# A mixture of experts with its gate and up products computed the other way round: weights stationary, gathered rows moving

## The chip, the cores and the metric

One Trainium2 chip; the kernel runs on 1 of its cores. The metric is device time in microseconds (us) from one launch to its end. The kernel before took 2917.57 us (median of 3 runs, 2916.97 to 2921.46). Engines are named as in the profile: PE is the matrix engine (PEld its loading of stationary operands), ACT the scalar engine, DVE the vector engine, POOL the GpSimd engine, SP the engine that issues the plain DMAs.

## The reference, cut to what matters

Four residual layers follow each other on x of shape (4, 512, 512): a state-space mixer, a mixture of experts, causal attention, a low-rank mixture. The change is in the second:

```python
scores = softmax(x2d @ wg_router.T)                  # 2048 tokens, 32 experts
topk_w, topk_idx = top_k(scores, 6)                  # weights then divided by their sum
C = 2 * (T * 6 // 32)                                # 768 places per expert, in order of arrival
xe[e, place] = x2d[token]                            # gathered rows of each expert
g, u = xe @ w_gate[e], xe @ w_up[e]                  # (rows, 512) @ (512, 352)
ye = (silu(g) * u) @ w_down[e]                       # (rows, 352) @ (352, 512)
y[token] += topk_w * ye[e, place]                    # plus a shared expert on all tokens
```

All is in float32. How many rows an expert has depends on the data. With the inputs that the reference sets up, the 32 sorted counts computed from it begin 478, 449, 421, and the 19th (from which on the experts are given fewest rows) is 383.

## The kernel before, in words

`program` runs one stage after the other with a barrier between: `mamba`, `router`, `experts`, a second `experts` that is skipped unless an expert has more rows than the first pass takes, `attention`, `low_rank`. `router` also runs the shared expert, stores the normalised rows and the residual in DRAM (`xn_rows`, `x_rows`), scatters each expert's list of tokens and weights into `slots`, and (`rank`) orders the experts by their number of rows.

`experts` handles two experts per round, the even one with q = 0 and the odd one with q = 1, in 16 rounds. In the first 9 rounds each expert has 4 tiles of 128 rows, in the last 7 it has 3: 18 x 4 + 14 x 3 = 114 tiles. Every factor is split in two float32r parts (high and low), and each product is three matmuls: high by high, high by low, low by high. The engines have written-out programs that run in order and meet at semaphores:

- POOL, for each expert r: read the list of tokens, gather its 3 or 4 tiles of rows by indirect DMA into `xg` (L1205), then add the results of expert r - 2 to `x_rows` by indirect DMA, tile by tile as `y_ready` allows (L1183 to L1189), then copy the weights `ws` (L1212). `xg` and the results `yo` have two buffers, one for each q.
- PE, for each tile n: turn the next tile's 4 chunks of 128 x 128 (`turn`, L1355); gate and up (`wide`, `product`): the row chunk is the stationary operand, 352 weight columns move, 4 chunks x 3 matmuls each; between gate and up, turn the hidden rows of the tile before in 3 chunks (`turn_hidden`, L1378); then the down product of the tile before (`down`): 3 x 3 matmuls with 512 columns moving. The first turn of the next expert therefore stands in an expert's last tile.
- ACT: rounds to the high parts (`x_high`, `h_high`, and `split` for weights), computes silu (`gate`), and scales results by the routing weight into `yo` (`output`, L1249). DVE: the low parts and silu(g) * u (`hidden`).
- SP: lists and weights of the next experts, and the stores of attention weights that the same stage splits on the side.

The line that sets POOL's order is this part of its `one_round`:

```python
for k in range(c):
    eng.indirect_dma_start(xg[:, q, k, :], None, dr["xn"], ...)   # gather of expert (i, q)
if not at_begin(i):
    add_rows(i - 1, s, q, chain)                                   # results of expert (i - 1, q)
```

Of the kernel before, what the change touches and what calls it, by code (L numbers as in the profile page):

```python
# [17 lines left out]
ALU = mybir.AluOpType  # L18
# [24 lines left out]
COMMON, LONG = 4, 18  # L43
# [555 lines left out]
def router(nc, io, xs, cst, tbl, zi, order, most, scattered, dr):  # L599

    with ExitStack() as ctx:
# [159 lines left out]
        def _(eng):  # L761
# [98 lines left out]
            def rank(chain):  # L860
# [12 lines left out]
                chain.done(eng.tensor_tensor(full, pairs[:, LONG, :], tot[:, 0, :], ALU.mult))  # L873
# [3 lines left out]
                chain.done(eng.tensor_reduce(mx[0:1, 0, 0:1], tot[:, 0, :], AX_X, ALU.max))  # L877
                chain.done(eng.tensor_reduce(mx[0:1, 1, 0:1], full, AX_X, ALU.add))
                chain.done(eng.scalar_tensor_tensor(mx[0:1, 2, 0:1], mx[0:1, 1, 0:1], float(P), mx[0:1, 0, 0:1],
                                                    ALU.add, ALU.max))  # L880
# [128 lines left out]
def experts(nc, io, cst, zi, order, dr, name, parts, most=None, also=False):  # L1009


    with ExitStack() as ctx:
# [6 lines left out]
        CT = CAP // P  # L1019
        WIDE = max(c for _, c, _ in parts)  # L1020
        BOUNDS = [(sum(r for r, _, _ in parts[:j]), sum(r for r, _, _ in parts[:j + 1])) for j in range(len(parts))]
        ROUNDS = BOUNDS[-1][1]

        def tiles(i, s):

            if isinstance(i, int):
                return sum(2 * c * max(min(i, hi) - lo, 0) for (lo, hi), (_, c, _) in zip(BOUNDS, parts))
            lo, c = BOUNDS[s][0], parts[s][1]
            return i * (2 * c) + (tiles(lo, s) - 2 * c * lo)
# [7 lines left out]
        def count(i, s):  # L1037
            if isinstance(i, int):
                return next((c for (lo, hi), (_, c, _) in zip(BOUNDS, parts) if lo <= i < hi), 0)
            return parts[s][1]  # L1040

# [4 lines left out]
        def place(i, s, n):  # L1046

            if n < 0:
                i, n = i - 1, n + 2 * count(i - 1, s)
            elif n >= 2 * count(i, s):  # L1050
                i, n = i + 1, n - 2 * count(i, s)
            return i, n // count(i, s), n % count(i, s)
# [13 lines left out]
        xg = sb("xg", [P, 2, WIDE, D])  # L1066
        x_hi = sb("x_hi", [P, 2, D], F32R)
        x_lo = sb("x_lo", [P, 2, D], F32R)
        sg = sb("sg", [P, 2, F])
        h = sb("h", [P, 2, MF * P])  # L1070
        h_hi = sb("h_hi", [P, MF * P], F32R)
        h_lo = sb("h_lo", [P, MF * P], F32R)
        yo = sb("yo", [P, 2, WIDE, D])
# [13 lines left out]
        hT_ps, h_hi_ready, h_lo_ready = sem("hT_ps"), sem("h_hi_ready"), sem("h_lo_ready")  # L1087
# [13 lines left out]
        def if_reached(eng):  # L1101
            if most is None:
                return nullcontext()
            return eng.If(eng.value_load(most, min_val=0, max_val=TOKENS + P) > COMMON * P)
# [16 lines left out]
        def split_at(n, c):  # L1121

            return [j for j in range(3) if min(j, c - 1) == n % c]
# [4 lines left out]
        def _(eng):  # L1128
# [12 lines left out]
            def load_expert(i, s, q):  # L1141
                c, r, first = count(i, s), i * 2 + q, parts[s][2]
# [3 lines left out]
                eng.dma_start(idx[:, q, 0:c, :], dr["slots"][0:SLOTS, :].rearrange("(r p) o -> p r o", p=P)  # L1146
                              [:, bass.ds(e * CT + first, c), :], allow_slow_non_contiguous=True).then_inc(idx_ld[q], 16)
# [30 lines left out]
        def _(eng):  # L1178
            def add_rows(i, s, q, chain):


                for c in range(count(i, s)):
                    eng.wait_ge(y_ready, tiles(i, s) + (q * count(i, s) + c + 1))  # L1183
                    if c == 0:
                        after(eng, y_added[1 - q], half_tiles(i + q, s) * 16)
                        after(eng, y_added[q], half_tiles(i, s) * 16)
                    chain.done(eng.tensor_tensor(idxa[:, q, c:c + 1], idxs[:, c:c + 1], zi[:, 0:1], ALU.add))  # L1187
                    eng.indirect_dma_start(dr["x"], bass.IndirectOffsetOnAxis(ap=idxa[:, q, c:c + 1], axis=0),  # L1188
                                           yo[:, q, c, :], None, compute_op=ALU.add).then_inc(y_added[q], 16)  # L1189
# [4 lines left out]
            def one_round(i, s):  # L1194
                chain = Steps(eng, pstep)
                c = count(i, s)
                for q in range(2):
                    eng.wait_ge(idx_ld[q], i * 16 + 16)
# [16 lines left out]
            with if_reached(eng):  # L1215
                chain = Steps(eng, pstep)
                chain.done(eng.memset(none[:, :], 0.0))
                chain.done(eng.memset(idxp[:, :, :], 0))
                chain.clear()
# [9 lines left out]
        def _(eng):  # L1229
            def split(j, r, q, free):  # L1230
                eng.wait_ge(w_ld[j], (r + 1) * (32 if j == 2 else 16))
# [4 lines left out]
            def x_high(t, n):  # L1236
                eng.wait_ge(xT_ps, t + 1)

                after(eng, u_ps, t - 1)
                eng.activation(x_hi[:, n % 2, :], ps[:, 0, :], ACT.Copy).then_inc(x_hi_ready, 1)  # L1240

            def output(i, s, n):
                t = tiles(i, s) + n
                r, q, c = place(i, s, n)
                eng.wait_ge(y_ps, t + 1)
                if c == 0:
                    eng.wait_ge(ws_ready, r * 2 + q + 1)
                    after(eng, y_added[q], half_tiles(r, s) * 16)
                eng.activation(yo[:, q, c, :], ps[:, 6 + n % 2, :], ACT.Copy, scale=ws[:, q, c:c + 1]).then_inc(y_ready, 1)  # L1249

            def h_high(t):
                eng.wait_ge(hT_ps, t + 1)

                after(eng, y_ps, t)
                eng.activation(h_hi[:, :], ps[:, 1, 0:MF * P], ACT.Copy).then_inc(h_hi_ready, 1)  # L1255

            def gate(t, n):
                eng.wait_ge(g_ps, t + 1)

                after(eng, h_ready, t - 1)  # L1260
                eng.activation(sg[:, n % 2, :], ps[:, 2 + 2 * (n % 2), 0:F], ACT.Silu).then_inc(sg_ready, 1)

            def one_round(i, s):
                c = count(i, s)
                for n in range(2 * c):
                    t, q = tiles(i, s) + n, n // c
                    if not (at_end(i) and n == 2 * c - 1):
                        x_high(t + 1, n + 1)
                    if not (at_begin(i) and n < 2):
                        output(i, s, n - 2)  # L1270
                    if not (at_begin(i) and n < 1):
                        h_high(t - 1)
                    gate(t, n)
                    if not (at_end(i) and q == 1):
                        for j in split_at(n, c):
                            split(j, i * 2 + q + 1, (q + 1) % 2, tiles(i, s) + q * c)
                    if also and n == c - 1:
                        eng.wait_ge(a_ld, i * 16 + 16)
                        after(eng, a_stored, i * 32)
                        eng.activation(a_hi[:, :], a_raw[:, :], ACT.Copy).then_inc(a_hi_ready, 1)  # L1280

            with if_reached(eng):
                for j in range(3):
                    split(j, 0, 0, 0)
                x_high(0, 0)
                rounds(eng, one_round)
                end, s = ROUNDS - 1, len(parts) - 1
                c = count(end, s)
                output(end, s, 2 * c - 2)
                h_high(tiles(end, s) + 2 * c - 1)  # L1290
                output(end, s, 2 * c - 1)

        @block.vector
        def _(eng):
            def split(j, r, q):
# [1069 lines left out]
```

## Time and profile before

| what | value |
|---|---|
| median of 3 runs | 2917.57 us |
| profiled execution, its own time | 2922.16 us |
| its span, first to last instruction | 2920.1 us |
| PE busy over the span | 2707.2 us, 93% |
| DVE, ACT, POOL busy | 1552.2, 1188.1, 789.6 us |
| mean granted PE clock | 0.962 |
| expert stage, first to last PE instruction | 1052.59 to 1825.33 us |

Busy time of PE is the union of its matmuls, which overlap: a matmul's duration is longer than the time from its start to the next one's. What a matmul costs in a dense stretch is read from start to start. A time in brackets behind a row of the timeline is how long the engine had stood, and what ended that.

### The profile page before, as it was taken

The numbers are of one execution on the slowest core, as the hardware profiler recorded it, in microseconds if no ns is written. First come the engines' busy times: TensorE is split into PE (matmuls) and PEld (weight loads), VectorE is DVE, ScalarE is ACT, GpSimd is POOL, SyncE is SP. The second block draws the span as 40 slices with busy tenths as digits, with TensorE's granted clock in tenths as the row PEclk, the third lists the DMA queues.
The fourth block names the chain that finished last, engine by engine and source line by source line (L and its number), as shares of the span: only waits on it lengthen the run. The fifth ranks groups of instructions, "written<-read, shape, count | busy, mean of one in ns | idle before, by whom it ended". The sixth has DMA issues, their size and how long they took to land. (4 is left out here: it accounts for less than half of the span.)

```text
span 2920.1 us, 38987 instructions
## 1 busy us (share of the span) xinstructions
PE 2707.2 (93%) x13730; PEld 2093.1 (72%) x13730; DVE 1552.2 (53%) x2878; ACT 1188.1 (41%) x2345; POOL 789.6 (27%) x837
## 2 busy tenths in 40 slices
PE   7899998999699969999999999599999999999798
PEld 4665646656577759999999999477777777777454
DVE  5565656645544434444445554366666566666432
ACT  4333243332222134444445554355555455555211
POOL 0432414234044434444444543111111011110000
PEclk9999999999699989999999999799999999999899
DMA  5000000000200067777778886722322322320000
GB/s 211 1 1 1 1 0 0 0 1 1 75 29 29 30 179 211 197 177 211 196 179 228 243 227 164 240 85 102 116 73 102 107 83 102 116 73 30 30 29 29
DMA packets 139181, 285.11 MB, mean 98 GB/s; under 512 B 29580, under 2 KB 46732, under 8 KB 138988
## 3 DMA queue, kind: packets, MB, share of 16 engines
q1 hardware_dynamic: 108300, 219.17, 22.3%
q0 software_dynamic: 28608, 59.89, 10.4%
q10 hardware_dynamic: 2128, 4.19, 0.4%
q8 instruction: 81, 1.33, 0.2%
q14 instruction: 64, 0.52, 0.1%
HBM read 219.68 MB, written 66.88 MB: 98 GB/s over the span
## 5 line engine op out<-in xcount | busy, mean ns | idle before, releaser
L1361 PE MATMUL e_ps<-e_w_hi,e_x_hi 128*128 128x352 f32 x912 | 314.7, 345 | 0.0
L1362 PE MATMUL e_ps<-e_w_lo,e_x_hi 128*128 128x352 f32 x912 | 297.0, 326 | 0.0
L1363 PE MATMUL e_ps<-e_w_hi,e_x_lo 128*128 128x352 f32 x912 | 295.7, 324 | 0.0
L1668 ACT ACTIVATE t_pr<-t_ps,t_nb,t_rs 128x128 f32<-128x128 f32 (+3 forms) x256 | 156.8, 616 | 261.0 <-DVE t_nb L1785 260.9
L1188 POOL DMA_INDIRECT x_rows<-e_yo,e_idxa x114 | 182.7, 1603 | 32.2 <-POOL e_idxa L1187 32.2
L1919 PE MATMUL t_ps<-t_w_hi,t_x_hi 128*128 128x512 f32 (+1 forms) x512 | 181.9, 355 | 7.0 <-ACT t_qr L1633 5.4
L1979 PE MATMUL t_ps<-t_kT,t_qT 128*128 128x512 f32 (+3 forms) x512 | 177.4, 445 | 2.9 <-issue 2.9
L1240 ACT ACTIVATE e_x_hi<-e_ps 128x512 fp32r<-128x512 f32 x114 | 68.1, 597 | 267.8 <-PE e_ps L1355 267.8
L1361 PEld LDWEIGHTS e_ps<-e_w_hi,e_x_hi 128*128 128x128 f32 x912 | 173.6, 190 | 0.0
L1921 PE MATMUL t_ps<-t_w_hi,t_x_lo 128*128 128x512 f32 (+1 forms) x512 | 173.5, 339 | 0.0
L1920 PE MATMUL t_ps<-t_w_lo,t_x_hi 128*128 128x512 f32 (+1 forms) x512 | 173.4, 339 | 0.0
L509 PE MATMUL a_ps<-a_xnT,a_w_in 128*128 128x512 f32 x384 | 173.4, 615 | 0.0
L1362 PEld LDWEIGHTS e_ps<-e_w_lo,e_x_hi 128*128 128x128 f32 x912 | 173.2, 190 | 0.0
L1363 PEld LDWEIGHTS e_ps<-e_w_hi,e_x_lo 128*128 128x128 f32 x912 | 172.2, 189 | 0.0
L1307 DVE TENSOR_TENSOR e_h_lo<-e_ps,e_h_hi 128x384 fp32r<-128x384 f32 x114 | 63.6, 558 | 166.2 <-ACT e_h_hi L1255 166.2
L1302 DVE TENSOR_TENSOR e_x_lo<-e_ps,e_x_hi 128x512 fp32r<-128x512 f32 x114 | 78.8, 691 | 122.6 <-ACT e_x_hi L1240 122.6
L509 PEld LDWEIGHTS a_ps<-a_xnT,a_w_in 128*128 128x128 f32 x384 | 75.7, 198 | 94.5 <-issue 94.5
L1805 DVE TENSOR_TENSOR t_pT_lo<-t_ps,t_pT_hi 128x512 fp32r<-128x512 f32 (+1 forms) x176 | 112.3, 638 | 52.3 <-ACT t_pT_hi L1678 52.0
L381 DVE SCALAR_TENSOR_TENSOR a_acc<-a_raw,a_cw,a_acc 128x512 f32<-128x512 f32 x144 | 119.7, 841 | 33.4 <-ACT a_acc L286 30.0
L1582 POOL TENSOR_TENSOR t_ssq<-t_ssq,t_eps 128x4 f32<-128x4 f32 x64 | 12.7, 199 | 459.7 <-DVE t_ssq L1772 459.7
L1361 PE MATMUL e_ps<-e_w_hi,e_h_hi 128*128 128x512 f32 x342 | 134.9, 394 | 1.4 <-DVE e_h_lo L1307 1.4
L1363 PE MATMUL e_ps<-e_w_hi,e_h_lo 128*128 128x512 f32 x342 | 135.3, 395 | 0.0
(311 smaller groups left out, 6743.8 us busy)
## 6 DMA issues: line engine op xcount, KB each, us to landing
t_w_hi<-att_hi SPq DMA_DIRECT2D x32, 1024.0 KB, 5.2
t_w_lo<-att_lo SPq DMA_DIRECT2D x32, 1024.0 KB, 7.5
e_raw_g<-in_w_gate SPq DMA_DIRECT2D x32, 704.0 KB, 4.1
e_raw_u<-in_w_up SPq DMA_DIRECT2D x32, 704.0 KB, 4.2
e_raw_d<-in_w_down SPq DMA_DIRECT2D x32, 512.0 KB, 4.2
e_a_raw<-in_w_att SPq DMA_DIRECT2D x16, 640.0 KB, 10.8
att_hi<-e_a_hi SPq DMA_DIRECT2D x16, 640.0 KB, 6.5
att_lo<-e_a_lo SPq DMA_DIRECT2D x16, 640.0 KB, 8.7
```

What stands on the lines that cost most here:

```text
L381: ins = eng.scalar_tensor_tensor(acc[:, m % 2, :], raw[:, m % 2, k:k + SEQ], cw[:, m, k:k + 1], acc[:, m % 2, :], ALU.mult, ALU.add)
L509: mm = eng.matmul(ps[:, 2 + m % 4, :], w_in[:, k, c0:c0 + P], xnT[:, k, :], start=(k == 0), stop=(k == KD - 1))
L1188: eng.indirect_dma_start(dr["x"], bass.IndirectOffsetOnAxis(ap=idxa[:, q, c:c + 1], axis=0), yo[:, q, c, :], None, compute_op=ALU.add).the ...
L1361: eng.matmul(out, hi, w_hi[w][:, q, k, :], start=(k == 0), stop=False)
L1362: eng.matmul(out, hi, w_lo[w][:, q, k, :], start=False, stop=False)
L1363: mm = eng.matmul(out, lo, w_hi[w][:, q, k, :], start=False, stop=(k == ks - 1))
L1668: ins = eng.activation(pr[:, (g * NU + u) % PRS, k * w:(k + 1) * w], ps[:, (g * NU + u) % 2, k * w:(k + 1) * w], ACT.Exp, bias=nb[:, c:c + 1],
L1805: eng.tensor_tensor(pT_lo[at].rearrange("p j h n -> p h j n"), ps[:, 2 + (g * NU + u) % 2, 0:nh * (i + 1) * P].rearrange("p (h j n) -> p h ...
L1919: eng.matmul(out, xh, wh, start=(k == 0), stop=False)
L1920: eng.matmul(out, xh, wl, start=False, stop=False)
L1921: mm = eng.matmul(out, xl, wh, start=False, stop=(k == ks - 1))
L1979: eng.matmul(ps[:, bank, k * w:(k + 1) * w], qT[:, par, h, chunk(i)], kT[:, par, 0:w], start=True, stop=False)
```

## The change

The gate and up weights become the stationary operand, 128, 128 and 96 of their 352 columns at a time (m = 0, 1, 2), and all rows of an expert move past them in one matmul: 512, 448 or 384 columns. The products come out with hidden units on partitions, which is how `down` needs them, so `turn_hidden` goes. To have all rows of an expert at hand, the four turns of the next expert, the down products of the expert before and the three wide steps are interleaved by a small table, `BETWEEN`: T is a turn of the next expert's tile c, D a down product of the last expert's tile c, and the list of m stands ahead of wide step m. Experts are divided 2 with 512 rows, 16 with 448, 14 with 384; the second pass runs if an expert has more than that. `xg` and `yo` lie in the residual's SBUF buffer `xs`, which is free here, since the residual was stored in DRAM and `attention` loads it again. The list of tokens comes in two DMAs, since the last tile can have 64 rows.

```diff
-COMMON, LONG = 4, 18
+PARTS = ((1, 512), (8, 448), (7, 384))
...
-        xg = sb("xg", [P, 2, WIDE, D])
-        x_hi = sb("x_hi", [P, 2, D], F32R)
...
+        xg = xs[:, 0:2 * WIDE, :].rearrange("p (q c) d -> p q c d", q=2)
+        yo = xs[:, 2 * WIDE:4 * WIDE, :].rearrange("p (q c) d -> p q c d", q=2)
+        x_hi = sb("x_hi", [P, 2, KD, NW], F32R)
...
+        BETWEEN = {0: [("T", 0)], 1: [("D", 0), ("T", 1), ("D", 1)], 2: [("T", 2), ("D", 2), ("T", 3)], 3: [("D", 3)]}
...
+            def wide(i, s, q, m):
+                k, M_, N = q * MF + m, hidden_rows(m), rows(i, s)
+                if m == 0:
+                    eng.wait_ge(x_lo_ready, tiles(i, s) + (q + 1) * count(i, s))
+                after(eng, h_ready, i * (2 * MF) + (k - 1))
+                at = slice(m * P, m * P + M_)
+                for j in range(2):
+                    if m == 0:
+                        eng.wait_ge(lo_ready[j], i * 2 + q + 1)
+                    out = ps[0:M_, 2 + 2 * (k % 2) + j, 0:N]
+                    for d in range(KD):
+                        eng.matmul(out, w_hi[j][:, q, d, at], x_hi[:, q, d, 0:N], start=(d == 0), stop=False)
+                        eng.matmul(out, w_hi[j][:, q, d, at], x_lo[:, q, d, 0:N], start=False, stop=False)
+                        mm = eng.matmul(out, w_lo[j][:, q, d, at], x_hi[:, q, d, 0:N], start=False, stop=(d == KD - 1))
...
-            def turn_hidden(t, n):
...
+                for m in range(MF):
+                    M_ = hidden_rows(m)
+                    eng.matmul(out, h_hi[0:M_, q, m, at], w_hi[2][0:M_, q, m, :], start=(m == 0), stop=False)
...
+            def one_expert(i, s, q):
+                begin, end = at_begin(i) and q == 0, at_end(i) and q == 1
+                for m in range(MF + 1):
+                    for what, c in BETWEEN[m]:
+                        if what == "T" and not end and c < count(following(i, s, q)[0], s):
+                            turn(following(i, s, q)[0], s, following(i, s, q)[1], c)
+                        if what == "D" and not begin and c < count(before(i, s, q)[0], s):
+                            down(before(i, s, q)[0], s, before(i, s, q)[1], c)
+                    if m < MF:
+                        wide(i, s, q, m)
```

The order on PE before, in the loop over rounds, at the last tile of a pair's first expert (`e_xg` is the gathered rows, `e_xg_ld1` the semaphore of the second expert's gathers, `e_h` the hidden rows, `e_y_ready` counts results taken by ACT):

```order
L1361 MATMUL e_ps<-e_w_hi,e_h_hi 128x512 [waits e_y_ready,e_h_lo_ready]
...
L1099 REGISTER_ALU [waits e_xg_ld1]
L1355 MATMUL e_ps<-cst,e_xg 128x128 [waits e_x_lo_ready]
L1355 MATMUL e_ps<-cst,e_xg 128x128 x3
L1361 MATMUL e_ps<-e_w_hi,e_x_hi 128x352 [waits e_h_ready,e_x_lo_ready]
...
L1378 MATMUL e_ps<-cst,e_h 128x128 [waits e_h_lo_ready,e_h_ready]
L1378 MATMUL e_ps<-cst,e_h 128x128 x2
...
L1361 MATMUL e_ps<-e_w_hi,e_x_hi 128x352 [waits e_lo_ready0]
```

The turn that waits for the next expert's gathers stands in this expert's last tile, three tiles behind the down product of the expert before.

The order on PE now, where one expert ends and the next begins (`xs` is where the gathered rows lie, L1433 the down product of the expert before, L1417 the wide step):

```order
L1433 MATMUL e_ps<-e_w_hi,e_h_hi 128x512 [waits e_y_ready]
...
L1401 MATMUL e_ps<-cst,xs 128x128 [waits e_x_lo_ready]
...
L1417 MATMUL e_ps<-e_x_hi,e_w_hi 96x448 [waits e_h_ready]
...
L1433 MATMUL e_ps<-e_w_hi,e_h_hi 128x512 [waits e_y_ready]
...
L1401 MATMUL e_ps<-cst,xs 128x128 [waits e_x_lo_ready,e_xg_ld0]
L1401 MATMUL e_ps<-cst,xs 128x128 x3
L1417 MATMUL e_ps<-e_x_hi,e_w_hi 128x448 [waits e_lo_ready0,e_h_ready,e_x_lo_ready]
```

The last down product of one expert and the first turn of another, which waits for gathers, are neighbours, and the turn stands ahead of the expert's first wide step.

The order on POOL now, in a round (`e_xT_ps` counts turned tiles, `e_idx_ld` the lists, L1229 the gathers, L1212 the addition of results):

```order
L1216 TENSOR_TENSOR e_idxs<-e_idxp,zi 128x4 [waits e_xT_ps,e_idx_ld0]
L1227 TENSOR_TENSOR e_idxp<-e_idx,zi 128x4 [waits e_pstep]
L1229 DMA xs<-xn_rows,e_idxp 128x512 [waits e_pstep]
L1229 DMA xs<-xn_rows,e_idxp 128x512 x3
L1211 TENSOR_TENSOR e_idxa<-e_idxs,zi 128x1 [waits e_y_ready]
L1212 DMA x_rows<-xs,e_idxa 2816x512 [waits e_pstep]
...
L1236 TENSOR_TENSOR e_ws<-e_idx,e_none 128x4 [waits e_y_ready]
L1216 TENSOR_TENSOR e_idxs<-e_idxp,zi 128x4 [waits e_xT_ps,e_idx_ld1]
```

Gathers of an expert, additions of the expert two before, then the next expert's gathers: this sequence is the one of before.


## Rows read from the trace of the kernel before

**Rows 1.** Busy time by windows, expert stage: busy us (instructions) per engine, granted clock, DMA.

```profile
1100.00:1500.00 400.00, 400.00 (x2381) 371.84 (x2380) 186.30 (x230) 185.83 (x289) 185.05 (x223) 1.00 0.77 197
1540.00:1800.00 260.00, 260.00 (x1551) 242.03 (x1550) 136.88 (x162) 136.71 (x202) 121.93 (x152) 1.00 0.84 227
```

**Rows 2.** Who PE waited for, whole run: us in total, times, longest.

```profile
PE e_ps L1355 <- DMA e_xg<-xn_rows,e_idxp: 23.1, 1, 23.1
```

**Rows 3.** Timeline of PE, one tile: start us, duration us, instruction, count.

```profile
1499.85 0.33 PE L1361 MATMUL e_ps<-e_w_hi,e_x_hi 128*128 128x352 f32 x1
...
1501.30 0.49 PE L1378 MATMUL e_ps<-cst,e_h 128*128 128x128 f32 x3
...
1501.79 0.33 PE L1362 MATMUL e_ps<-e_w_lo,e_x_hi 128*128 128x352 f32 x1
...
1503.57 0.39 PE L1361 MATMUL e_ps<-e_w_hi,e_h_hi 128*128 128x512 f32 x1
...
1505.66 0.60 PE L1355 MATMUL e_ps<-cst,e_xg 128*128 128x128 f32 x4
...
1506.26 0.32 PE L1362 MATMUL e_ps<-e_w_lo,e_x_hi 128*128 128x352 f32 x1
```

**Rows 4.** Timeline, the expert stage's last result.

```profile
1824.93 0.40 PE L1363 MATMUL e_ps<-e_w_hi,e_h_lo 128*128 128x512 f32 x1
...
1826.60 1.55 POOL L1188 DMA_INDIRECT x_rows<-e_yo,e_idxa  x1 [0.28 <-POOL e_idxa L1187]
```

**Rows 5.** Timeline of POOL, an addition with its three gathers right behind it.

```profile
1729.77 1.57 POOL L1188 DMA_INDIRECT x_rows<-e_yo,e_idxa  x1 [0.28 <-POOL e_idxa L1187]
...
1732.27 1.02 POOL L1205 DMA_INDIRECT e_xg<-xn_rows,e_idxp  x1 [0.28 <-POOL e_idxp L1203]
...
1735.51 0.94 POOL L1205 DMA_INDIRECT e_xg<-xn_rows,e_idxp  x1 [0.30 <-issue]
```

**Rows 6.** Timeline of POOL, the stage's first and fourth gather; the second expert's fourth.

```profile
1042.93 1.01 POOL L1205 DMA_INDIRECT e_xg<-xn_rows,e_idxp  x1 [0.28 <-POOL e_idxp L1203]
...
1046.76 2.35 POOL L1205 DMA_INDIRECT e_xg<-xn_rows,e_idxp  x1 [0.30 <-issue]
...
1056.78 0.95 POOL L1205 DMA_INDIRECT e_xg<-xn_rows,e_idxp  x1 [0.30 <-issue]
```

**Rows 7.** Timeline of PE: a stand in the first stage; the expert stage's start.

```profile
76.26 1.97 PE L521 MATMUL a_ps<-cst,a_xc 128*128 128x128 f32 x8 [8.15 <-ACT a_xB L299]
...
1052.59 1.11 PE L1355 MATMUL e_ps<-cst,e_xg 128*128 128x128 f32 x4 [23.07 <-DMA e_xg<-xn_rows,e_idxp]
...
1055.88 0.64 PE L1361 MATMUL e_ps<-e_w_hi,e_x_hi 128*128 128x352 f32 x1
...
1061.01 0.32 PE L1363 MATMUL e_ps<-e_w_hi,e_x_lo 128*128 128x352 f32 x1
```

**Rows 8.** The gathers' line (L1205), all 114.

```profile
DMA to landing us min/median/max: 3.4/3.8/7.3
```

**Rows 9.** Windows around two stalls of PE, columns as in rows 1.

```profile
76.00:85.00 9.00, 7.91 (x16) 4.11 (x17) 0.00 (x0) 1.88 (x4) 4.04 (x4) 0.51 0.00 0
...
1052.50:1061.00 8.50, 7.00 (x25) 6.60 (x26) 3.11 (x3) 2.52 (x5) 4.51 (x5) 0.50 1.00 355
```

**Rows 10.** Timeline of PE, the shared expert's down product.

```profile
1018.81 0.40 PE L988 MATMUL r_ps<-r_w_lo,r_h_hi 128*128 128x512 f32 x1
...
1019.37 0.50 PE L987 MATMUL r_ps<-r_w_hi,r_h_hi 64*128 64x512 f32 x1
...
1020.26 0.50 PE L987 MATMUL r_ps<-r_w_hi,r_h_hi 128*128 128x512 f32 x1
...
1020.84 0.40 PE L989 MATMUL r_ps<-r_w_hi,r_h_lo 128*128 128x512 f32 x1
```

**Rows 11.** Timeline of DVE, the end of the ranking.

```profile
1016.46 0.17 DVE L877 TENSOR_REDUCE r_mx<-r_tot 1x1 f32<-1x32 f32 x1
...
1017.13 0.67 DVE L903 TENSOR_TENSOR xs<-xs,r_ps 128x512 f32<-128x512 f32 x1
```

More of the change, by code:

```diff
@@ L1006, in router, with experts @@
         clear_semaphores(nc, sems)
-def experts(nc, io, cst, zi, order, dr, name, parts, most=None, also=False):
+def experts(nc, io, xs, cst, zi, order, dr, name, parts, most=None, also=False):
     with ExitStack() as ctx:
@@ L1257, in gate, with x_high @@
[L1257 to L1261, printed above, removed]
-            def one_round(i, s):
[L1264 to L1280, printed above, removed]
+            def x_high(i, s, q, c):
+                n = q * count(i, s) + c
+                R = rows(i, s, c)
+                eng.wait_ge(xT_ps, tiles(i, s) + (n + 1))
+                after(eng, u_ps, (i * 2 + q - 1) * MF)
+                eng.activation(x_hi[:, q, :, c * P:c * P + R],
+                               ps[:, n % 2, :].rearrange("p (k n) -> p k n", k=KD)[:, :, 0:R], ACT.Copy).then_inc(x_hi_ready, 1)
@@ L1289, in _, with split @@
-                output(end, s, 2 * c - 2)
-                h_high(tiles(end, s) + 2 * c - 1)
-                output(end, s, 2 * c - 1)
+                for c in range(count(end, s)):
+                    output(end, s, 1, c)
         @block.vector
         def _(eng):
-            def split(j, r, q):
-                eng.wait_ge(hi_ready[j], r + 1)
+            def split(j, i, q):
+                eng.wait_ge(hi_ready[j], i * 2 + q + 1)
                 eng.tensor_tensor(w_lo[j][:, q, :, :], raw[j][:, :, :], w_hi[j][:, q, :, :].bitcast(F32), ALU.subtract)\
@@ new lines, in down @@
+            def down(i, s, q, c):
+                n = q * count(i, s) + c
+                R = rows(i, s, c)
+                if c == 0:
+                    eng.wait_ge(lo_ready[2], i * 2 + q + 1)
+                    eng.wait_ge(h_lo_ready, (i * 2 + q) * MF + MF)
+                after(eng, y_ready, tiles(i, s) + (n - 1))
+                out, at = ps[0:R, 6 + n % 2, :], slice(c * P, c * P + R)
+                for m in range(MF):
+                    M_ = hidden_rows(m)
+                    eng.matmul(out, h_hi[0:M_, q, m, at], w_hi[2][0:M_, q, m, :], start=(m == 0), stop=False)
+                    eng.matmul(out, h_hi[0:M_, q, m, at], w_lo[2][0:M_, q, m, :], start=False, stop=False)
+                    mm = eng.matmul(out, h_lo[0:M_, q, m, at], w_hi[2][0:M_, q, m, :], start=False, stop=(m == MF - 1))
+                mm.then_inc(y_ps, 1)
@@ new lines, in one_expert @@
+            def one_expert(i, s, q):
+                begin, end = at_begin(i) and q == 0, at_end(i) and q == 1
+                for m in range(MF + 1):
+                    for what, c in BETWEEN[m]:
+                        if what == "T" and not end and c < count(following(i, s, q)[0], s):
+                            turn(following(i, s, q)[0], s, following(i, s, q)[1], c)
+                        if what == "D" and not begin and c < count(before(i, s, q)[0], s):
+                            down(before(i, s, q)[0], s, before(i, s, q)[1], c)
+                    if m < MF:
+                        wide(i, s, q, m)
@@ L1408, in _ @@
+            def one_round(i, s):
+                one_expert(i, s, 0)
+                one_expert(i, s, 1)
             with if_reached(eng):
-                turn(0, 0, 0)
+                for c in range(count(0, 0)):
+                    turn(0, 0, 0, c)
                 rounds(eng, one_round)
                 end, s = ROUNDS - 1, len(parts) - 1
-                n = 2 * count(end, s) - 1
-                turn_hidden(tiles(end, s) + n, n)
-                down(end, s, n)
+                for c in range(count(end, s)):
+                    down(end, s, 1, c)
```

265 lines of the change are left out of this document (133 added, 132 removed).

## The prediction

> **What bounds the kernel now.** I read the windows of the expert stage first. PE is busy in all of 400 and all of 260 us at a granted clock of 1.00, while ACT, DVE and POOL stay under 53% [rows 1]. The list of waits says the same: PE stood once for a gather, 23.1 us, at the stage's start [rows 2]. So the stage goes at PE's pace, and every change of PE's work there counts in full, as does every new time in which PE stands. The timeline of one tile gives the prices [rows 3]. Wide matmuls of 352 columns start (1501.30 - 1499.85) / 9 = 0.161 us apart, 0.000457 per column. The group of three hidden turns costs 1501.79 - 1501.30 - 0.161 = 0.33. The nine down matmuls cost 1505.66 - 1503.57 = 2.09, so 0.232 each, 0.000454 per column. The four turns of rows cost 1506.26 - 1505.66 - 0.161 = 0.44.
>
> **PE's own work.** There are 114 tiles before and after (72 + 42). The hidden turns go: 114 x 0.33 = -37.6. Wide columns were 114 x 24 x 352 = 963,072; now each expert has 3 steps x 24 matmuls = 72, so 2 x 72 x 512 + 16 x 72 x 448 + 14 x 72 x 384 = 976,896. That is 13,824 more at 0.000457: +6.3. Down products and turns of rows keep their counts. By these terms alone the stage would be 31 us shorter.
>
> **The order, and a loop that closes.** POOL keeps its order: gathers of expert r, additions of r - 2, gathers of r + 1. Only the last addition lets the next gathers out. Before, the turn that waits for r + 1's gathers stands in expert r's last tile, behind the whole of the tiles before it, and PE didn't wait there [rows 2]. Now `BETWEEN` puts D3 of r - 2 as the last thing in phase r - 1 (D2, in front of the third wide step, for experts of three tiles), and T0 of r + 1 first in phase r, ahead of wide step 0. T0 needs the gathers, the gathers stand on POOL behind the addition of D3, and PE executes in order: between D3 and T0 it has nothing else. It stands for the whole chain, once an expert, from r = 2 to r = 30: 29 times.
>
> The chain, link by link. From the start of a down product's last matmul to the start of its addition: 1826.60 - 1824.93 = 1.67, less 0.23 for the matmul itself, 1.44 [rows 4]. From an addition's start to the first gather behind it: 1732.27 - 1729.77 = 2.50 [rows 5]. From the first of four gathers to PE's turn: 1052.59 - 1042.93 = 9.66 [rows 6, 7]. The last of these is issued 1046.76 - 1042.93 = 3.83 after the first, so 5.83 of it is landing. With three gathers behind an addition the last is issued 1735.51 - 1732.27 = 3.24 after the first [rows 5]; with the same landing 9.07. Landing is 3.8 at the median and 7.3 at most [rows 8]. I take 5.83, between these, since here the gathers come out right behind additions and not, as mostly before, alone; 3.8 and 7.3 are the ends.
>
> - r - 2 of 4 tiles, r + 1 of 4: 1.44 + 2.50 + 9.66 = 13.60, 15 times (r - 2 = 0 to 14).
> - r - 2 of 4 tiles, r + 1 of 3: 1.44 + 2.50 + 9.07 = 13.01, 3 times (15 to 17).
> - both of 3: the third wide step lies between D2 and T0 and covers 24 x 384 x 0.000457 = 4.2, so 8.8, 11 times (18 to 28).
>
> Together 204 + 39 + 97 = +340. With landing at 3.8 it is 29 x 2.03 = 59 less, with 7.3 it is 43 more.
>
> **The clock behind a stall.** After PE had stood 8.15 us in the first stage and 23.07 us at the expert stage's start [rows 7], the granted clock was 0.51 and 0.50 in the 9 and 8.5 us that followed [rows 9], the lower of the two levels (1.2 GHz); in the expert stage's long windows it is 1.00 [rows 1]. What this costs: 17 wide steps from 1055.88 to 1061.01 took 5.13 instead of 17 x 0.161 = 2.74, so 2.4 lost; the four turns took 1.11 instead of 0.60, 0.5 lost [rows 3, 7]. Each stall of 9 to 14 us lies between those two rows, so 2.9 each: 29 x 2.9 = +84. Ends: nothing, and half of 8.5, 4.25 each (+123). The Trainium skill (TensorE: Matmul & The Clock Gate, section HAM oscillation) says that a kernel whose matmuls wait for data in every pass of a loop falls to the low clock in every pass and not once. Both rows agree; by that rule the 84 is due in full, and were the clock lost only at the first stall, 81 of it would go.
>
> **The start.** T0 of expert 1 now stands in phase 0 ahead of wide step 0, and waits for expert 1's gathers. The fourth is issued at 1056.78 [rows 6] and lands 3.8 to 7.3 later [rows 8], at 1060.6 to 1064.1; the first wide matmul started at 1055.88 [rows 7], or some 1.3 later with three more groups of turns ahead of it. So +3 to +8; I take +6.
>
> **What I cost at nothing.** The ranking has some seven more small DVE operations; three of its kind take 1017.13 - 1016.46 = 0.67, so 1.5 us more. The first residual addition behind them ends at 1017.80, and PE's third result tile begins at 1020.26, 2.46 later [rows 10, 11]: covered by 0.9; without it at most 1.5. The rows' new place costs no copy, since the residual goes to DRAM and back already. The second list DMA lands a phase before its use. DVE and ACT process about as many columns as before in longer instructions and have half their time free [rows 1]; without that margin PE would wait for each expert's last step, but the stalls give them more time, not less. One cost is open: the third contraction step of `down` now has 96 rows where it had 128 with zeros. The nearest row is the shared expert's 64-row step: seven matmul intervals from 1018.81 to 1020.84 took 2.03 where 7 x 0.232 is 1.63, so 0.40 lost around a change to 64 rows and back [rows 10]. If 96 rows do the same it is 114 x 0.4 = +45.6; the other end is 0 (a gain is excluded: the columns that move stay 512). I take 0 and keep 45.6. The Trainium skill (TensorEngine Tiling (Array Packing), sections Available Configurations and Key Properties) names row tilings of 128, 64 and 32 and says that switching between them drains TensorE; by it a 96-row matmul, in none of the smaller, would run as 128 and cost 0, and only if it did count as a switch the 45.6.
>
> **The sum.** +340 + 84 - 37.6 + 6.3 + 6 = +399. The profiled execution took 2922.2, so 3321; the median of the runs is 4.6 lower: 3316. Low end: landing 3.8, no clock loss, start +3: 281 - 31 + 3 = +253, 3170. High end: landing 7.3, clock 4.25, start +8 and the 96-row loss: 383 + 123 - 31 + 8 + 46 = +529, 3446.
>
> **Rivals.**
> - Loop without clock loss: the clock holds over stalls of 9 to 14 us. The list above without 84: 3232. Against it both stands in [rows 7, 9]; for it only that no stall in the expert stage itself was seen behind a warmed PE.
> - Loop and 96-row loss: 3316 + 46 = 3362. For it the 64-row step; against it that only 64 was seen.
> - The loop doesn't close, and the kernel is faster. This holds if gathers of r + 1 leave POOL before D3's addition does, which is the point that decides: then T0 finds its rows, and -37.6 + 6.3 + 6 = -25 gives 2892. For it: before, PE waited for gathers only once. Against it: POOL's sequence in the new order, in which the gathers stand behind the addition that waits for D3.
> - The second pass runs: an expert has more rows than its part takes. The counts of the reference's inputs, 478, 449, 421 at the head and 383 at rank 18, stay within 512, 448 and 384, the last by one row. It would take the places behind these, 2 x 256 + 16 x 320 + 14 x 384 = 11,008 rows against the 13,568 of the first pass, so about 0.81 of a stage that PE now fills for 773 us: +626, 3942.
>
> **Chances.** Loop with clock loss 0.72, its own range 3255 to 3400 (landing 3.8 to 7.3 at 2.9 for the clock); loop without clock loss 0.10; with the 96-row loss 0.10; loop open 0.05; the rest, the second pass among them, 0.03, all slower but for 0.01 within 0.2%, which is about what a measurement of this kernel can tell from no change. So faster 0.05, same 0.01, slower 0.94. The range 3200 to 3420 takes in all three cases with the loop closed, and leaves out the open loop and the far ends of both bounds.
>
> **What would show it.** Right: PE waits for the gathers' landing some 29 times more, 13 to 14 us each in the first part and about 9 in the second, in front of the turn at the head of each expert; PE is busy about 70% of the stage (826 of 1172 us); windows behind each stall show a clock near 0.5; the hidden turns are gone and the wide step's matmuls start 448 x 0.000457 = 0.205 apart. Wrong: PE still at 100% in the stage (the loop is open), clock 1.00 right behind stalls (the 84 falls), or down products whose 96-row steps lie wider apart than 0.232 (the 45.6 is due).

## The result, and the profile after

The changed kernel took 3292.51 us (median of 4 runs, 3289.38 to 3293.59), the kernel before 2917.27 beside it: a ratio of 1.1279, 95% interval 1.1261 to 1.1297. Forecast were 3316 and a range of 3200 to 3420. The profiled execution's span went from 2920.1 to 3290.6 us.

Read the expert stage first, as before. This is the windows view of the changed kernel over the stretch that [rows 1] showed, and over the whole stage (columns as there):

```profile
1100.00:1500.00 400.00, 251.10 (x1142) 208.62 (x1140) 107.20 (x125) 115.84 (x162) 129.77 (x145) 0.79 0.47 125
...
1050.70:2193.80 1143.10, 805.27 (x3786) 692.77 (x3786) 356.36 (x416) 377.99 (x529) 362.36 (x429) 0.83 0.50 135
```

PE, busy in all of those 400 us before, is busy in 251, and the clock's mean is 0.79. The list of waits of PE, which answers to [rows 2], names the cause in its first line (us in total, times, longest):

```profile
PE e_ps L1401 <- DMA xs<-xn_rows,e_idxp: 358.4, 31, 23.1
```

Of the 31 waits one is the old one at the stage's head (23.1 us) and one belongs to the start; 29 are the forecast stands, one an expert. The stage's 3786 matmuls are those of one pass (32 x 72 wide, 114 x 9 down, 114 x 4 turns), so the second pass, one of the rivals, did not run. The timeline of the changed kernel shows a short one (results and gathers of three tiles). Columns are start us, duration us, engine and line, tile; in brackets how long the engine had stood and what ended it:

```profile
1850.68 0.69 ACT L1278 ACTIVATE xs<-e_ps,e_ws 128x512 f32<-128x512 f32 x1 [0.87 <-PE e_ps L1435]
...
1851.91 1.57 POOL L1212 DMA_INDIRECT x_rows<-xs,e_idxa  x1 [0.28 <-POOL e_idxa L1211]
1852.94 0.76 POOL L1236 TENSOR_TENSOR e_ws<-e_idx,e_none 128x3 f32<-128x3 f32 x1
1853.10 0.76 POOL L1216 TENSOR_TENSOR e_idxs<-e_idxp,zi 128x4 uint32<-128x4 uint32 x1
1853.94 0.20 POOL L1227 TENSOR_TENSOR e_idxp<-e_idx,zi 128x3 uint32<-128x3 uint32 x1
1854.41 1.02 POOL L1229 DMA_INDIRECT xs<-xn_rows,e_idxp  x1 [0.28 <-POOL e_idxp L1227]
...
1857.00 0.94 POOL L1229 DMA_INDIRECT xs<-xn_rows,e_idxp  x1 [0.30 <-issue]
...
1860.81 0.90 PE L1401 MATMUL e_ps<-cst,xs 128*128 128x128 f32 x3 [6.00 <-DMA xs<-xn_rows,e_idxp]
```

Follow it down: a result scaled by ACT, its addition issued at 1851.91, the weights and twice the list copied, the first gather at 1854.41, 2.50 us behind the addition as in [rows 5], the third at 1857.00, and 3.81 us later the turn. PE stood 6.00 of this; the rest lay beside the third wide step. A stand with four tiles, in which everything lies open:

```profile
1150.05 0.40 PE L1435 MATMUL e_ps<-e_w_hi,e_h_lo 96*128 96x512 f32 x1
...
1151.71 1.56 POOL L1212 DMA_INDIRECT x_rows<-xs,e_idxa  x1 [0.28 <-POOL e_idxa L1211]
1152.75 1.64 POOL L1236 TENSOR_TENSOR e_ws<-e_idx,e_none 128x4 f32<-128x4 f32 x1
1154.35 1.43 POOL L1216 TENSOR_TENSOR e_idxs<-e_idxp,zi 128x4 uint32<-128x4 uint32 x1
1155.86 0.20 POOL L1227 TENSOR_TENSOR e_idxp<-e_idx,zi 128x4 uint32<-128x4 uint32 x1
1156.33 1.03 POOL L1229 DMA_INDIRECT xs<-xn_rows,e_idxp  x1 [0.28 <-POOL e_idxp L1227]
...
1160.19 0.95 POOL L1229 DMA_INDIRECT xs<-xn_rows,e_idxp  x1 [0.30 <-issue]
...
1163.70 1.12 PE L1401 MATMUL e_ps<-cst,xs 128*128 128x128 f32 x4 [13.26 <-DMA xs<-xn_rows,e_idxp]
```

And the next one, which is longer by 3.4 us. Rows of SP (SPq) are DMAs that it issues:

```profile
1190.37 0.40 PE L1435 MATMUL e_ps<-e_w_hi,e_h_lo 96*64 96x512 f32 x1
...
1192.03 1.44 POOL L1212 DMA_INDIRECT x_rows<-xs,e_idxa  x1 [0.28 <-POOL e_idxa L1211]
...
1194.86 0.33 SPq L1158 DMA_DIRECT2D e_raw_d<-in_w_down  x1
...
1195.38 0.33 SPq L1159 DMA_DIRECT2D e_raw_d<-in_w_rest  x1
1195.40 1.02 POOL L1229 DMA_INDIRECT xs<-xn_rows,e_idxp  x1 [0.28 <-POOL e_idxp L1227]
1195.76 0.42 SPq L1179 DMA_DIRECT2D att_hi<-e_a_hi  x1
1196.23 0.42 SPq L1180 DMA_DIRECT2D att_lo<-e_a_lo  x1
1196.70 1.29 SPq L1188 DMA_DIRECT2D e_a_raw<-in_w_att  x1
...
1199.26 0.94 POOL L1229 DMA_INDIRECT xs<-xn_rows,e_idxp  x1 [0.30 <-issue]
...
1207.43 1.11 PE L1401 MATMUL e_ps<-cst,xs 128*128 128x128 f32 x4 [16.67 <-DMA xs<-xn_rows,e_idxp]
```

The chain of instructions is the same, but the fourth gather now takes from 1199.26 to 1207.43 to reach PE, 8.17 us, where in the stand before it took 3.51 (1160.19 to 1163.70). In between SP had issued the next down weights and the attention part's two stores and load. This happens once a round, at every second stand. The 18 stands in which a result of four tiles ends the chain come to 266.1 us, the 11 short ones to 66.1: 332.2 together. Below, the long stands are the nine of these 18 beside which SP issues the attention part, the even stands the other nine, and the short stands the 11.

The clock behind a stand, windows of the changed kernel (each pair: the first us behind a stand, then the rest of the phase):

```profile
1163.70:1168.20 4.50, 4.50 (x14) 4.12 (x15) 0.69 (x1) 0.60 (x1) 0.00 (x0) 0.50 0.00 0
1168.20:1190.80 22.60, 22.56 (x111) 18.43 (x110) 8.34 (x11) 9.21 (x14) 5.69 (x6) 1.00 0.45 99
1207.40:1211.90 4.50, 4.47 (x14) 4.09 (x15) 0.69 (x1) 0.60 (x1) 0.00 (x0) 0.50 0.00 0
1211.90:1234.80 22.90, 22.89 (x112) 18.69 (x110) 8.33 (x11) 9.21 (x14) 5.82 (x6) 0.98 0.41 98
1860.80:1864.40 3.60, 3.59 (x13) 3.60 (x14) 0.69 (x1) 0.60 (x1) 0.00 (x0) 0.50 0.90 313
1864.40:1883.00 18.60, 18.56 (x100) 16.63 (x98) 6.53 (x8) 8.09 (x12) 6.56 (x10) 0.99 0.65 184
```

The granted clock is 0.50 in the first 3.6 to 4.5 us, the 1.2 GHz level, after stands of 13.26, 16.67 and 6.00 us, and 0.98 to 1.00 after that. Over all 29 stands the time at the low level behind a stand is 2.9 to 6.0 us, 4.7 on average. So the clock comes back sooner than at the stage's start in [rows 9].

### The profile page after: what moved, and what is told of

Same layout as the page of the kernel before. It is cut to its first block and busy times, and to the rows that moved or that the text cites. A ratio compares the mean times of both kernels' runs of the same rounds, so it can differ in the third digit from the quotient of the medians.

```text
span 3290.6 us, 37404 instructions
## 1 busy us (share of the span) xinstructions
PE 2743.2 (83%) x12956; PEld 2070.6 (63%) x12956; DVE 1537.1 (47%) x2848; ACT 1194.9 (36%) x2309; POOL 798.1 (24%) x838
## 5 line engine op out<-in xcount | busy, mean ns | idle before, releaser
L1401 PE MATMUL e_ps<-cst,xs 128*128 128x128 f32 x456 | 85.2, 320 | 359.0 <-DMA xs<-xn_rows,e_idxp 358.4
L1401 PEld LDWEIGHTS e_ps<-cst,xs 128*128 128x128 f32 x456 | 64.5, 164 | 381.0 <-issue 248.8
L1417 PE MATMUL e_ps<-e_x_hi,e_w_hi 128*128 128x448 f32 (+4 forms) x768 | 301.9, 393 | 0.0
L1418 PE MATMUL e_ps<-e_x_lo,e_w_hi 128*128 128x448 f32 (+4 forms) x768 | 293.0, 382 | 0.0
L1419 PE MATMUL e_ps<-e_x_hi,e_w_lo 128*128 128x448 f32 (+4 forms) x768 | 292.0, 380 | 0.0
L1352 DVE TENSOR_TENSOR e_h<-e_sg,e_ps 128x448 f32<-128x448 f32 (+5 forms) x96 | 57.1, 595 | 415.0 <-PE e_ps L1419 258.1
L1212 POOL DMA_INDIRECT x_rows<-xs,e_idxa x114 | 178.0, 1561 | 34.9 <-POOL e_idxa L1211 33.7
L1417 PEld LDWEIGHTS e_ps<-e_x_hi,e_w_hi 128*128 128x128 f32 (+1 forms) x768 | 156.0, 203 | 15.2
L1418 PEld LDWEIGHTS e_ps<-e_x_lo,e_w_hi 128*128 128x128 f32 (+1 forms) x768 | 154.8, 202 | 15.9
L1419 PEld LDWEIGHTS e_ps<-e_x_hi,e_w_lo 128*128 128x128 f32 (+1 forms) x768 | 152.3, 198 | 15.1
L1433 PE MATMUL e_ps<-e_w_hi,e_h_hi 128*128 128x512 f32 x342 | 139.9, 409 | 1.9 <-issue 1.9
```

The lines of the kernel that those rows point to most:

```text
L1401: mm = eng.transpose(ps[:, n % 2, chunk(k)], xg[:, q, c, chunk(k)], ident)
L1417: eng.matmul(out, w_hi[j][:, q, d, at], x_hi[:, q, d, 0:N], start=(d == 0), stop=False)
L1418: eng.matmul(out, w_hi[j][:, q, d, at], x_lo[:, q, d, 0:N], start=False, stop=False)
L1419: mm = eng.matmul(out, w_lo[j][:, q, d, at], x_hi[:, q, d, 0:N], start=False, stop=(d == KD - 1))
L1433: eng.matmul(out, h_hi[0:M_, q, m, at], w_hi[2][0:M_, q, m, :], start=(m == 0), stop=False)
```

## The experiments

All of them start from the changed kernel; each edit is told against it.

**Gathers first on POOL.** If the loop is what costs, opening it on POOL must give the time back and show the shorter PE work. The lists of two experts are kept apart (`idxs` gets a place for each q), so that the gathers can go ahead of the additions; the very first gather goes ahead of the loop:

```diff
-        idxs = sb("idxs", [P, WIDE], U32)
+        idxs = sb("idxs", [P, 2, WIDE], U32)
...
             def one_round(i, s):
+                gather(i, s, 1, chain)
+                if not at_begin(i): add_rows(i - 1, s, 0, chain)
+                weights(i, s, 0)
+                if not at_end(i): gather(i + 1, s, 0, chain)
+                if not at_begin(i): add_rows(i - 1, s, 1, chain)
+                weights(i, s, 1)
```

> POOL issues the gathers of expert r + 1 ahead of the additions of r - 2 (lists of two experts kept apart, nothing else changed). Loop theory: the 29 stands of PE in front of an expert's first turn (335 us in the changed kernel's trace) and the low clock behind them (63 us, worked out from the lengths of the phases) go, and the shorter PE work is left: the stage falls from 1143 to about 747 us, the time to about 2891 us (2885 to 2897), faster than the kernel before; granted clock 1.00 throughout the stage. Rival, transfers: the gathers are slow because of what else the DMA engines move at an expert's end, and the order on POOL matters little; then the stands stay for the most part and the time is over 3200. Rival, lists: POOL waits for the next list of tokens instead, and some stands stay, 2900 to 3000.

Measured: 2925.14 us (10 runs), ratio to before 1.0015, interval 1.0004 to 1.0026. 367 of the 375 us that the change had cost are back, so the rival of slow transfers is out as a main cause. But 2891 was expected: the rest is what the rival of the lists had described. Its list of PE's waits, and a piece of its timeline:

```profile
PE e_ps L1411 <- DMA xs<-xn_rows,e_idxp: 45.3, 10, 23.2
```

```profile
1555.03 0.33 SPq L1158 DMA_DIRECT2D e_raw_d<-in_w_down  x1
...
1556.87 1.26 SPq L1188 DMA_DIRECT2D e_a_raw<-in_w_att  x1
...
1559.92 0.40 SPq L1167 DMA_DIRECT2D e_idx<-slots  x1
...
1566.78 0.54 POOL L1216 TENSOR_TENSOR e_idxs<-e_idxp,zi 128x4 uint32<-128x4 uint32 x1 [11.93 <-DMA e_idx<-slots]
```

POOL is free early now and stands 11.93 us for the list of tokens, which SP issued at 1559.92 behind down weights and attention part, and which took until 1566.6 to arrive. In five phases of the three-tile part this left PE standing 3.0 to 3.8 us, 17.1 in all, with the low clock behind each.

**Lists early on SP.** The same, with the list of the next expert issued ahead of the down weights:

```diff
                 for j, part in enumerate((load_gate, load_up, load_down)):
+                    if j == 2 and not (at_end(i) and q == 1):
+                        load_list(following(i, s, q)[0], s, following(i, s, q)[1])
```

> Gathers first on POOL, and the list of the next expert's tokens loaded on SP ahead of the down weights and the attention part instead of behind both. Theory, what was left in the first such kernel (2925) are five stands of 3 to 4 us in which POOL had waited for the list (17 us), and the low clock behind them (12 us): both go, 2895 (2888 to 2900), and the stage is bounded by PE as it was before, with 31 us less work: faster than before by 0.8%. Rival, the gathers in those phases are late for another reason (POOL's own operations, transfers): 2915 to 2925.

Measured: 2895.47 us, ratio 0.9924, interval 0.9907 to 0.9940. The five stands are gone: PE waits for gathers twice, both at the stage's start.

**The same with the turn late and D3 early**, with the order table of "T0 late as well" below:

> As the kernel with early lists, and the next expert's first turn behind the first wide step and D3 ahead of the third, as in the table tried before. Theory: the 3 us of the stage's start go too and nothing else changes, since PE is busy throughout: 2891 (2885 to 2897). Rival: the later turns leave ACT and DVE too little time before the next wide step, and PE waits for them: over 2900.

Measured: 2889.62 us, ratio 0.9906, interval 0.9889 to 0.9922. This beats both kernels. Its waits and its windows, over the stretch of [rows 1] and the whole stage:

```profile
PE e_ps L1420 <- DMA xs<-xn_rows,e_idxp: 24.4, 1, 24.4
```

```profile
1100.00:1500.00 400.00, 400.00 (x2003) 336.03 (x2002) 183.60 (x216) 196.56 (x282) 212.63 (x241) 1.00 0.75 205
...
1051.70:1790.30 738.60, 734.56 (x3786) 635.89 (x3786) 354.43 (x416) 370.75 (x529) 376.78 (x428) 1.00 0.74 209
```

PE is busy in 734.56 of 738.6 us at clock 1.00, with the same 3786 matmuls as the changed kernel, which needed 805.27 for them. This gives the two terms that can't be read from one trace: the clock cost 805.27 - 734.56 = 70.7 us, and PE's own work, 769.90 us busy between 1052.5 and 1825.5 in the kernel before (4560 matmuls), fell by 35.3. The order on PE differs a little between the two kernels of the first subtraction; against the kernel with early lists, which has the changed kernel's order on PE and is busy for 736.39 us, the terms are 68.9 and 33.5. A third reading agrees: the clock that is lost behind the 29 stands, (1 - granted clock) times the length, adds up to 68 us.

**Filling the stand.** Is it the standing that costs the clock? PE multiplies something that nobody reads while it would stand; waits and order stay:

```diff
+                if not at_begin(i) and not end:
+                    fill(i, s, q, 28 if <three tiles> else 56)      # condition shortened; unused matmuls, N = rows of the expert
                 for m in range(MF + 1):
```

> While PE stands it multiplies something that nobody reads: 56 matmuls of 448 columns (11.5 us) in front of the turn where the stand is 12 to 18 us, 28 of 384 (4.9 us) where it is 6 us; waits and order unchanged. Theory, the clock falls because PE stood: the stands' length in total stays (fill plus rest 335 us), the first wide step runs at full speed, and the time falls by most of 63 us, to about 3232 (3225 to 3245). Rival, the first wide step is slow for another reason (its weights or rows arrive, transfers at that moment): no gain, 3290. Rival, the clock term is as large as forecast, 84: 3210.

Measured: 3258.58 us, 34 less. The direction is the theory's, the size isn't. In the nine long stands 4.7 to 6.7 us of rest were left behind the fill, and the clock still fell there; in the short and even stands the rest was 0.8 to 2.6 us, and it held behind 17 of the 20. Hence a second fill, 72 in the long stands:

> As the first fill, but 72 matmuls instead of 56 in the nine long stands, so that about 2 us of rest are left there as in the others. Theory, the first fill left the low clock behind the stands in which 4.7 to 6.7 us of rest remained: nine more stands lose their 2.3 us, 3258 - 20 = 3238 (3230 to 3245), and the clock is 1.00 behind every stand. Rival, the long stands cost the clock for another reason (the transfers in them): 3258.

Measured: 3242.63 us (two runs, 3237.34 and 3247.93), 50 less than the changed kernel, within the range that was expected. Windows of this kernel directly behind three stands:

```profile
1163.94:1168.40 4.46, 4.46 (x24) 4.14 (x25) 0.69 (x1) 1.91 (x3) 0.00 (x0) 1.00 0.00 0
1205.86:1210.30 4.44, 4.44 (x16) 4.02 (x17) 0.69 (x1) 0.60 (x1) 0.00 (x0) 0.62 0.01 4
1838.00:1841.60 3.60, 3.59 (x22) 3.60 (x23) 0.69 (x1) 1.31 (x3) 0.00 (x0) 1.00 0.92 300
```

Against 0.50 at the same places of the changed kernel, the clock is 1.00, 0.62 and 1.00. The time fits the expectation, but the clock was to be 1.00 behind every stand, and it was so behind 21 of 29: behind a rest of 2.10 us the clock was full, behind one of 2.24 us it had fallen for a part of the window. Of the nine long stands, at which the longer fill was aimed and whose rests were 1.7 to 3.4 us, seven still lost it, mostly for a shorter time; of the nine even ones (0.8 to 2.4 us) one did. Two long stands kept the clock with the attention part's transfers in them, and an even one lost it without them, at a rest of 2.00 us, so the transfers do not decide it; nor does the length of the rest alone, and what else does is open. Filled time gave back 50 of the 70.7 us, with the chain as long as ever, and the clock lost behind the stands, counted as above, went from 68 to 25 us with the first fill and to 15 with the second. So most of the low clock comes from PE standing, not from the chain's transfers.

**D3 early.** How much of the stand is the place of D3 and T0 on PE? First D3 alone:

```diff
-        BETWEEN = {..., 2: [("T", 2), ("D", 2), ("T", 3)], 3: [("D", 3)]}
+        BETWEEN = {..., 2: [("T", 2), ("D", 2), ("T", 3), ("D", 3)], 3: []}
```

> The order table alone: D3 moves from behind the third wide step to ahead of it. Loop theory: the third wide step (24 x 448 columns, 4.9 us) then lies beside the chain from D3 to the turn in the 18 stands whose results have four tiles; 18 x 4.9 = 88 us less, 3204 (3195 to 3215). The 11 short stands stay at 6 us. Rival, transfers: the stand ends when DMA traffic of the expert's end is done, not so long after D3; no change, 3290.

Measured: 3178.54 us, 114 less instead of 88. PE's waits for gathers fell from 358.4 to 249.0 us. The even stands with four gathers lost 4.0 us each (13.4 to 9.4 at the median), less than the wide step's 4.9; the long ones lost some 6 (16.5 to 10.1), more than the step. The stand of 16.67 us above has become this:

```profile
1184.12 1.76 DVE L1334 TENSOR_TENSOR e_w_lo<-e_raw_d,e_w_hi 128x1536 fp32r<-128x1536 f32 x1 [0.75 <-ACT e_w_hi L1260]
...
1184.49 2.21 POOL L1229 DMA_INDIRECT xs<-xn_rows,e_idxp  x1 [0.30 <-issue]
...
1187.00 0.42 SPq L1179 DMA_DIRECT2D att_hi<-e_a_hi  x1
...
1191.70 1.11 PE L1401 MATMUL e_ps<-cst,xs 128*128 128x128 f32 x4 [10.30 <-DMA xs<-xn_rows,e_idxp]
```

The fourth gather is issued at 1184.49, before the attention part's first store at 1187.00, and still reaches PE only 7.21 us later. Its POOL instruction takes 2.21 us, where in the changed kernel's stand it took 0.94; it began while DVE was splitting the down weights (1184.12 to 1185.88). The same holds in 13 of the 15 stands with four gathers, the even ones too: there the fourth gather now takes 6.1 to 6.4 us to reach PE, formerly 3.5 to 3.7. In the other two the gather began before the split did, took 0.94 and 0.95 us on POOL and reached PE after 3.7, and those stands are 5.8 and 6.4 us long. What makes up for this is the distance from the addition to the first gather, which fell to 2.4 or 2.5 us from 3.37 and 4.62. So the move's 114 us hold two effects that were not foreseen, and that they nearly cancel in the even stands is luck. That the split holds up the gather is read from rows that lie side by side; no run moved it alone, and SP's next down weights, issued before that instruction ended, may have a part in it.

**T0 late as well.**

```diff
-        BETWEEN = {0: [("T", 0)], 1: [("D", 0), ("T", 1), ("D", 1)], ...
+        BETWEEN = {0: [], 1: [("D", 0), ("T", 0), ("D", 1), ("T", 1)], ...
```

> The order table alone: D3 ahead of the third wide step, and the next expert's first turn behind the first wide step and the first down product instead of ahead of both. Loop theory: 4.9 + 4.9 + 2.1 us of PE's work lie beside the chain for four tiles, 6.3 us more than before for three; stands of 15 us on average become 3 (18 x 3 = 56 us), those of 6 us go, and the start's 3 us too. 335 - 56 = 279 us less, and of the 63 us of low clock between a third and all: 2950 to 2990. Rival, transfers: 3200 or more.

Measured: 2935.86 us (7 runs), ratio to before 1.0048, interval 1.0031 to 1.0065: below the expected range, so the loop's price was right and what was left of it was not. PE's waits for gathers:

```profile
PE e_ps L1401 <- DMA xs<-xn_rows,e_idxp: 54.1, 12, 23.5
```

Beside the stage's head 30.6 us of stands are left, where 56 had been worked out; eleven stands of 2.2 to 3.3 us, and seven of the 18 are gone altogether. The working had kept 3 us in each of the 18. The eleven are just those whose fourth gather again takes 2.2 us on POOL beside the split of the down weights, and it lands after 6.0 to 7.1 us; in the other seven the last gather lands after 3.6 to 3.8. So what is left goes with this second collision.

**The attention part moved.** The collision by itself: SP's two stores and one load are issued between the gate and up weights, in mid-phase.

```diff
                 for j, part in enumerate((load_gate, load_up, load_down)):
+                    if also and q == 1 and j == 1:
+                        if not at_begin(i): store_part(i - 1)
+                        eng.dma_start(a_raw[:, :], io["w_att"][i]).then_inc(a_ld, 16)
```

> The changed kernel, with SP's attention part (two stores and a load of 640 KB each) issued between the gate and up weights of a round's second expert, in the middle of a phase, instead of behind its down weights, where the gathers of every second stand are issued. Theory, those transfers are why gathers land after 6.8 to 8.5 us in every second stand of the first 18 and after 3.5 in the others: the nine stands of 16 to 18 us fall to about 13.4, some 28 us less, 3264 (3255 to 3272). Rival, they are long because of the down weights or of something on POOL: no change, 3290.

Measured: 3248.99 us (two runs, 3244.59 and 3253.39), 43.5 less instead of 28, below the expected range. The same stand as above, formerly 16.67 us:

```profile
1188.76 1.44 POOL L1211 DMA_INDIRECT x_rows<-xs,e_idxa  x1 [0.28 <-POOL e_idxa L1210]
...
1191.60 0.34 SPq L1158 DMA_DIRECT2D e_raw_d<-in_w_down  x1
...
1192.13 1.02 POOL L1228 DMA_INDIRECT xs<-xn_rows,e_idxp  x1 [0.28 <-POOL e_idxp L1226]
...
1196.00 0.94 POOL L1228 DMA_INDIRECT xs<-xn_rows,e_idxp  x1 [0.30 <-issue]
...
1199.78 1.11 PE L1400 MATMUL e_ps<-cst,xs 128*128 128x128 f32 x4 [12.29 <-DMA xs<-xn_rows,e_idxp]
```

The fourth gather now takes 3.78 us from issue to turn (1196.00 to 1199.78) instead of 8.17, with the down weights still issued at 1191.60, ahead of the gathers as before. So the attention part made the difference. The long stands fell to 12.2, below the 13.4 expected: the addition's distance to the first gather is 3.37 us there and 4.62 in the others, because POOL's copies of list and weights take 1.72 and 0.19 us there and 1.64 and 1.43 in the others, and this stayed. In the changed kernel's trace the long copies end within 0.06 us of a split on DVE: the one of the weights with the split of the down weights, in both kinds of stand, and the one of the list with the split of the attention part, which only the even stands have there (1155.78 and 1155.73). This too is read from rows and not tested.

## Why the prediction was right, and which of its steps missed

The stage went from 773.0 to 1143.1 us, +370.1, and the terms are now separate:

| term | forecast | measured |
|---|---|---|
| 29 stands | +340 | +332.2 |
| clock behind them | +84 | +70.7 (with the start's) |
| PE's own work | -31.3 | -35.3 (the stage's start, at low clock before, included) |
| start of the stage | +6 | +3.1 |
| the rest: two small stands, less the idle time before | 0 | -0.6 |
| sum | +399 | +370.1 |

**The mechanism** was right, in place, number and condition: 29 stands, once an expert, from D3 to the turn, and opened by moving the gathers ahead of the additions (2925, and 2895 and 2890 once the lists came early too). The rival with the loop open was given 2892; the kernels that open it took 2895.47 and 2889.62, so the rival's time was sound and only its condition wasn't met.

**The size of the stands** came out within 3%, but not because each was right: three links were off, and it is luck that they balance.

1. Landing was taken as 5.83 us everywhere. From issue to PE it is 3.5 to 4.0 in the short and the even stands (near the median of [rows 8]) and 7.5 to 9.5 in the long ones, beyond the 7.3 that was taken as the upper end.
2. The distance from addition to first gather was 2.50, from a row of the three-tile part; in the four-tile part it was 3.37 or 4.62.
3. Three gathers go out over 2.60 us (1854.41 to 1857.00 above), not over the 3.24 of [rows 5], where the one between the two shown took 1.62 us on POOL.

So stands of four tiles were 13.4 and 16.5 (forecast 13.6), those of the middle 12.0 to 15.3 (13.0), the short ones 6.0 (8.8): +23 us in the first 18, -31 in the last 11. The step that failed is the choice of one landing time between two ends. The 5.83 is that of the fourth gather in [rows 6], whose own POOL instruction took 2.35 us, the two others shown there about 1; a split on DVE began just ahead of it:

```profile
1046.67 1.63 DVE L1297 TENSOR_TENSOR e_w_lo<-e_raw_g,e_w_hi 128x1408 fp32r<-128x1408 f32 x1 [7.26 <-ACT e_w_hi L1234]
```

In the trace of before 14 of the 114 gathers took 1.4 to 2.5 us on POOL, each beside such a split, and landed after 5.8 to 7.3, the upper end among them. In the loop no gather in front of the 29 stands was held up in this way (at most 1.03 us on POOL), so this row did not fit them. The long stands were late for a reason that neither end held: SP's attention part, which hangs on the same point of the program, as its rows at 1195.76 to 1196.70 above show.

**The clock** was priced from the stage's start, 2.9 us a stand; measured are 2.4. The step that failed is taking the length of the low clock from there: it was low for 4.7 us on average behind a stand in the loop and for 8.5 in [rows 9], in which PE also stood between its first turns. By the rule of the Trainium skill (TensorE: Matmul & The Clock Gate, section HAM oscillation), a kernel whose matmuls wait for data in each pass pays the low clock in each pass; this trace agrees, with 0.50 behind stands of all three kinds, and against the rival without clock loss (3232).

**The 96-row step** cost nothing. The timeline of the changed kernel, a down product's second and third contraction step:

```profile
1149.35 0.40 PE L1435 MATMUL e_ps<-e_w_hi,e_h_lo 128*128 128x512 f32 x1
1149.58 0.40 PE L1433 MATMUL e_ps<-e_w_hi,e_h_hi 96*128 96x512 f32 x1
1149.82 0.39 PE L1434 MATMUL e_ps<-e_w_lo,e_h_hi 96*128 96x512 f32 x1
```

Into the 96 rows and between them the matmuls start 0.23 to 0.24 us apart, as those of 128 do in [rows 3]. The rival of 46 us falls. The Trainium skill (TensorEngine Tiling (Array Packing), section Available Configurations) names row tilings of 128, 64 and 32; that a 96-row matmul runs as one of 128, without a switch, agrees with these rows.

**The start** cost 3.1 us, the lower end of the 3 to 8, since the second expert's fourth gather was issued at 1054.66 and not at 1056.78 as in [rows 6], and was in use 3.72 us later.

**What was costed at nothing** stayed there in sum: PE's work fell by what the terms said, and what was not foreseen, 1.89 us between the last wide step and the stage's last down products, is small.

**The range** given to the loop with the clock loss, 3255 to 3400, does not come out of its own terms at the upper end: landing 7.3 adds 43, so 3316 + 43 = 3359. The result lies inside either way.

## What to carry to other kernels

When a change of order makes the last consumer of one item and the first user of the next neighbours on an in-order engine, look for the engine on which the producer of the next stands behind the release of the last: between the two there is now nothing that covers the chain, and its whole length is paid in every pass. Work it out link by link from rows, and ask for each link what else is issued at that moment, since everything in a software pipeline tends to hang on the same points. Where such a loop costs, mend the order on the engine that closes it before touching the one that stands: here the reordered gathers and lists turned 13% slower into 0.8% faster.

## What the runs showed of the hardware

- The last gather of 128 rows in front of a stand took 3.5 to 4.0 us from issue to use, also where 704 KB of down weights had been issued 4 to 6 us ahead of it; it took 7.5 to 9.5 us where three transfers of 640 KB had been issued 2.5 to 3.5 us ahead of it, and 3.6 to 3.9 again in the same stands once these were moved.
- A gather whose POOL instruction began while DVE was splitting the down weights took 2.2 us on POOL, otherwise some 0.95, and landed after 6.0 to 7.3 us (13 stands with D3 early, 11 with T0 late; side by side, not tested alone).
- After PE had stood, the granted clock was 0.50 even behind stands of 6 us, and then full again after 2.9 to 6.0 us of work; matmuls that nobody reads, put in the stand, kept it at 1.00 behind 21 of 29.
- A contraction of 96 rows cost as much as one of 128 (0.23 us for 512 columns moving), and so did a stationary operand of 96 columns (0.20 us for 448) or of 64 (0.23 for 512).
